# One load of the rows of a pair into five places, for the first norm and for the residual, and new orders of work on all engines

**Trace summary.** The page is one execution under the profiler, slowest core; times in us unless marked ns, Lnnn a source line. Parts: engine busy times, 40 slices in busy tenths (PEclk is TensorE's granted clock), DMA queues, the critical chain, the costliest instruction groups (busy, mean ns, idle before and its releaser), DMA issues. The chain is left out here.

```text
span 768.9 us, 21760 instructions
## 1 busy us (share of the span) xinstructions
PE 644.1 (84%) x7947; PEld 522.4 (68%) x7947; DVE 555.7 (72%) x1612; ACT 551.6 (72%) x1347; POOL 504.3 (66%) x612
## 2 busy tenths in 40 slices
PE   2599297799999999998999989765419999999994
PEld 2599264588888788877788778654306777776774
DVE  6885356578999999997999979885445665555651
ACT  0977156699999888887899879763237777676770
POOL 7846513477778888988889887877541454454455
PEclk9799789899999999999999999997559999999998
DMA  8964539999989999998999888976126577766333
GB/s 287 235 171 94 166 66 156 148 162 174 157 160 166 164 174 163 180 169 154 166 159 188 173 151 150 172 125 121 45 55 154 122 160 156 155 117 107 57 35 36
DMA packets 286970, 110.55 MB, mean 144 GB/s; under 512 B 242350, under 2 KB 282011, under 8 KB 286608
## 3 DMA queue, kind: packets, MB, share of 16 engines
q1 hardware_dynamic: 275600, 98.42, 68.1%
q0 software_dynamic: 11264, 10.74, 8.4%
HBM read 34.29 MB, written 24.15 MB: 76 GB/s over the span
## 5 line engine op out<-in xcount | busy, mean ns | idle before, releaser
L1873 POOL DMA_INDIRECT out<-y,tok x56 | 89.3, 1594 | 106.2 <-DVE y L1846 105.3
L1531 POOL TENSOR_TENSOR pp<-p,pp 128x384 f16<-128x384 f32 x144 | 129.7, 915 | 29.5 <-ACT pp L1381 27.1
L1854 DVE TENSOR_TENSOR h<-g,h 128x432 f16<-128x432 f32 x96 | 58.4, 608 | 84.8 <-ACT h L1815 84.4
L692 PE MATMUL pj<-xt,wqkvh 128*128 128x256 f16 x648 | 110.3, 281 | 6.8 <-DVE qk L912 5.3
L912 DVE SCALAR_TENSOR_TENSOR qk<-pj,qk 128x512 f16<-128x512 f32 x108 | 73.6, 682 | 23.0 <-ACT qk L1346 23.0
L1580 POOL DMA_INDIRECT xg_d<-rows,sli x64 | 65.2, 1018 | 34.3 <-DVE sli L1196 19.4
L692 PE MATMUL pj<-xt,wqkvl 128*128 128x256 f16 x432 | 85.1, 280 | 0.0
L1381 ACT ACTIVATE pp<-p 128x384 f16<-128x384 f32 x144 | 73.9, 540 | 10.0 <-DMA pt<-pp 9.8
L1363 ACT ACTIVATE p<-sps,nm 128x144 f32<-128x144 f32 (+1 forms) x216 | 66.8, 397 | 17.6 <-POOL pp L1531 17.3
L1346 ACT ACTIVATE qk<-pj 128x512 f16<-128x512 f32 x108 | 68.2, 631 | 15.3 <-PE pj L692 14.6
L1363 ACT ACTIVATE p<-ptp,nm 128x144 f32<-128x144 f32 (+1 forms) x216 | 68.1, 423 | 12.8 <-DVE nm L883 11.6
(11 more groups left out here) (245 smaller groups left out, 2094.2 us busy)
## 6 DMA issues: line engine op xcount, KB each, us to landing
stage<-in_L_ffn_w SPq DMA_DIRECT2D x16, 384.0 KB, 5.8
xg_d<-zbuf SPq DMA_DIRECT2D x8, 588.0 KB, 6.6
stage<-in_L_ffn_w SPq DMA_DIRECT2D x8, 576.0 KB, 5.0
vi<-vimg_d SPq DMA_DIRECT2D x96, 32.5 KB
stage<-in_L_ffn_w SPq DMA_DIRECT2D x16, 192.0 KB, 5.7
hin<-in_txt SPq DMA_DIRECT2D x16, 192.0 KB
hres<-in_txt SPq DMA_DIRECT2D x16, 192.0 KB, 4.2
out<-h SPq DMA_DIRECT2D x16, 192.0 KB
```

The source lines that it names most:

```text
L692: mm = pe.matmul(bank[:, t * 256:(t + 1) * 256], (wqkvh, wqkvl)[w][:, b, c:c + P], xt[:, q, e, :], start=i == 0, stop=i == 4)
L1531: g.tensor_tensor(pl[:, u % NPB, :, :], p32[:, u % 2, :, IT:SEQ], ph[:, u % NPB, :, :], ALU.subtract).then_inc(S["pll"], 1)
L1854: v.tensor_tensor(h16[:, par, 1, m, c], g32[:, q % 2, :], h16[:, par, 0, m, c], ALU.subtract).then_inc(S["hld"], 1)
L1873: g.indirect_dma_start(out, bass.IndirectOffsetOnAxis(ap=tok[0:n, 1 - par, u, :], axis=0), y2[0:n, 1 - par, u, :], None, compute_op=ALU.ad ...
```

**Timings so far.**

- median of 3 runs: 773.08 us
- the profiled execution, its own time: 770.93 us
- its span: 768.9 us
- PE busy: 644.1 us (84%)
- DVE busy: 555.7 us (72%)
- ACT busy: 551.6 us (72%)
- POOL busy: 504.3 us (66%)
- first and last residual (DVE) start at: 161.0 and 546.6 us
- DMA moved: 110.55 MB

**Task.**

```python
h = _L0_tok_ref(x, ...)                    # patches -> rows, (32, 16, 192)
h = jnp.concatenate([h, txt], axis=1)      # (32, 144, 192)
# 12 heads of 64, causal softmax((Q K + mask) / 8) V, then W_O
h = h + _L0_attn_ref(_layernorm(h), W_Q, W_K, W_V, W_O)
# 8 experts, the best 2 of each row, capacity 864 rows per expert, gelu, hidden size 768
h = h + _L0_ffn_ref(_layernorm(h), Wr, w1, b1, w2, b2)
```

**Change tried.**

`hres` and its load are gone. The single load goes into one of five places, two in `hin` and three in the idle w2 part of `stage[:, 1]`, and waits for the residual of five pairs earlier instead of the norm of two pairs earlier. With that the order of the pieces in the lists of all engines was written anew, both for the repeating step and for the last one. In the repeating step, for instance, the ScalarE cast `high_x` of a pair moved from the end of one step to the start of the next, `rowmax(·, 0)` of VectorE moved from the start of a step to the end of the step before, and the transposes of SP moved by one place or two. The amount of arithmetic is the same.

```diff
         hin = sb("hin", [P, 2, 2, D], F32, att)
-        hres = sb("hres", [P, 2, 2, D], F32, att)
...
+
+        def h_in(p):
+
+            i = p % 5
+            if i < 2:
+                return hin[:, i, :, :]
+            c = 3 * FF + (i - 2) * 2 * D
+            return stage[:, 1, c:c + 2 * D].rearrange("p (j n) -> p j n", j=2)
 
...
             if s < TAIL:
+                item(1, 7)
                 pv(2, 3)
-                item(1, 7)
-                scores(1, 1)
                 item(1, 8)
                 merge(3, 1)
+                item(1, 9)
+                scores(1, 1)
                 pv(2, 4)
-                item(1, 9)
                 transpose_x(0)
                 pv(2, 5)
                 scores(1, 2)
...
                 pv(2, 6)
                 pv(2, 7)
                 item(0, 2)
+                scores(1, 3)
                 count(4)
-                scores(1, 3)
                 item(0, 3)
                 item(0, 4)
+                scores(0, 0)
                 transpose_r(3)
                 pv(1, 0)
                 pv(1, 1)
                 item(0, 5)
                 router(3)
-                scores(0, 0)
+                item(0, 6)
                 merge(2, 0)
-                item(0, 6)
                 pv(1, 2)
             else:
-                pv(2, 3); item(1, 7); merge(3, 1); scores(1, 1); item(1, 8); pv(2, 4); pv(2, 5); scores(1, 2)
-                count(4); item(1, 9); transpose_x(0); pv(2, 6); pv(2, 7); item(0, 0); item(0, 1); scores(1, 3)
-                item(0, 2); pv(1, 0); item(0, 3); pv(1, 1); item(0, 4); scores(0, 0); pv(1, 2); item(0, 5); pv(1, 3)
-                transpose_r(3); item(0, 6); item(0, 7); router(3); scores(0, 1); scores(0, 2); pv(1, 4); pv(1, 5)
-                merge(2, 0); merge(2, 1); scores(0, 3); pv(1, 6); pv(1, 7); count(3); transpose_r(2); item(0, 8)
-                pv(0, 0); router(2); pv(0, 1); merge(1, 0); item(0, 9); pv(0, 2); pv(0, 3); merge(1, 1); count(2)
-                pv(0, 4); pv(0, 5); pv(0, 6); pv(0, 7); transpose_r(1); router(1); merge(0, 0); merge(0, 1); count(1)
+                pv(2, 3); item(1, 7); scores(1, 1); item(1, 8); merge(3, 1); pv(2, 4); pv(2, 5); transpose_x(0)
+                scores(1, 2); item(1, 9); item(0, 0); pv(2, 6); pv(2, 7); scores(1, 3); count(4); item(0, 1); pv(1, 0)
+                item(0, 2); pv(1, 1); transpose_r(3); item(0, 3); router(3); scores(0, 0); pv(1, 2); pv(1, 3)
+                item(0, 4); item(0, 5); merge(2, 0); item(0, 6); pv(1, 4); pv(1, 5); scores(0, 1); scores(0, 2)
+                merge(2, 1); item(0, 7); count(3); pv(1, 6); pv(1, 7); item(0, 8); scores(0, 3); pv(0, 0); pv(0, 1)
+                transpose_r(2); router(2); pv(0, 2); pv(0, 3); merge(1, 0); item(0, 9); merge(1, 1); pv(0, 4)
+                pv(0, 5); pv(0, 6); pv(0, 7); count(2); transpose_r(1); router(1); merge(0, 0); merge(0, 1); count(1)
                 transpose_r(0); router(0); count(0)
...
                 for j in range(2):
-                    ch.done(v.bn_stats(bst[:, j, :], hin[:, q, j, :]), "bst")
+                    ch.done(v.bn_stats(bst[:, j, :], h_in(p)[:, j, :]), "bst")
...
-                    v.tensor_scalar(xn[:, j, :], hin[:, q, j, :], mv[:, j, 0:1], rstd[:, j:j + 1], ALU.subtract, ALU.mult).then_inc(S["xna"], 1)
+                    v.tensor_scalar(xn[:, j, :], h_in(p)[:, j, :], mv[:, j, 0:1], rstd[:, j:j + 1], ALU.subtract, ALU.mult).then_inc(S["xna"], 1)
...
                 wait(v, "wod", 2 * p + 2)
-                wait(v, "hres_ld", 16 * (p + 1))
+                wait(v, "hin_ld", 16 * (p + 1))
                 wait(v, "outd", stored(p))
-                v.scalar_tensor_tensor(h1[:, :, :], po[:, 0:2 * D].rearrange("p (j n) -> p j n", j=2), 1.0 / WS, hres[:, q, :, :],
+                v.scalar_tensor_tensor(h1[:, :, :], po[:, 0:2 * D].rearrange("p (j n) -> p j n", j=2), 1.0 / WS, h_in(p),
...
             if s < TAIL:
                 top_at(4)
-                rowmax(1, 0)
-                rowmax(1, 1)
+                place_img(6, 2)
                 low(1, 6)
                 place_img(5, 0)
+                shift(4)
                 chosen(4)
+                total(4)
+                inv(2, 1)
+                rowmax(1, 1)
+                norm(2, 1)
+                inv_total(4)
+                low(1, 7)
                 keep_k(1)
-                low(1, 7)
-                one_hot(4)
-                inv(2, 1)
-                place_img(5, 1)
-                norm(2, 1)
-                rowmax(1, 2)
-                low(1, 8)
-                total(4)
-                marks(4)
                 residual(3)
                 stats2(3)
-                stats(-1)
-                inv_total(4)
+                next_ids(5)
...
             if s < TAIL:
+                cast_i(2, 7)
+                cast(2, 6)
+                high_x(0)
+                cast(2, 7)
+                exp_r(4)
+                high_a(2, 0)
+                high(1, 7)
                 exps(1, 0)
-                high(1, 7)
-                put_k(0, 0)
                 exps(1, 1)
+                high_a(2, 1)
                 high(1, 8)
-                exp_r(4)
+                cast(1, 0)
+                high(1, 9)
                 cast_i(1, 0)
                 cast_i(1, 1)
-                cast(1, 0)
-                high_a(2, 1)
                 cast(1, 1)
-                high(1, 9)
                 evac_x(0)
                 exps(1, 2)
                 exps(1, 3)
                 high(0, 0)
+                cast(1, 2)
+                high_a(2, 2)
                 cast_i(1, 2)
                 cast_i(1, 3)
-                cast(1, 2)
+                high(0, 1)
+                put_k(0, 0)
                 cast(1, 3)
-                high(0, 1)
-                high_a(2, 2)
                 high_r(3)
                 high(0, 2)
                 exps(1, 4)
+                exps(1, 5)
...
             if s < TAIL:
+                low_i(2, 7)
                 low_p(2, 6)
                 low_p(2, 7)
+                low_a(2, 0)
                 send(5, 1, 0)
-                send(5, 1, 1)
                 low_x(0)
+                low_p(1, 0)
                 low_i(1, 0)
                 low_i(1, 1)
-                low_p(1, 0)
                 low_p(1, 1)
-                low_a(2, 0)
+                send(5, 1, 1)
+                low_a(2, 1)
                 inv_h(3)
-                low_a(2, 1)
+                low_p(1, 2)
                 low_i(1, 2)
                 low_i(1, 3)
-                low_p(1, 2)
                 low_p(1, 3)
...
                     return
-                wait(sp, "xna", 2 * (p - 1))
+                wait(sp, "h1d", p - 4)
                 wait(sp, "hin_ld", 16 * p)
-                sp.dma_start(hin[:, q, :, :], h_of(p)).then_inc(S["hin_ld"], 16)
-
-            def load_res(off):
-                p, q = s - off, (par + off) % 2
-                if not live(p):
-                    return
-                wait(sp, "h1d", p - 1)
-                wait(sp, "hres_ld", 16 * p)
-                sp.dma_start(hres[:, q, :, :], h_of(p)).then_inc(S["hres_ld"], 16)
+                sp.dma_start(h_in(p), h_of(p)).then_inc(S["hin_ld"], 16)
 
             def load_vi(off, j):
...
             if s < TAIL:
-                load_vi(2, 1)
-                turn_p(2, 2)
                 load_h(-1)
                 turn_p(2, 3)
+                store_v(1)
+                store_h(3)
                 load_vi(1, 0)
-                store_h(3)
-                load_res(2)
-                store_v(1)
                 turn_p(1, 0)
                 turn_a(2, 0)
+                load_vi(1, 1)
                 turn_p(1, 1)
                 turn_a(2, 1)
+                turn_p(1, 2)
             else:
-                turn_p(2, 2); load_vi(2, 1); turn_p(2, 3); load_res(2); turn_a(2, 0); turn_p(1, 0); load_vi(1, 0)
-                turn_p(1, 1); turn_a(2, 1); load_res(1); store_h(3); turn_p(1, 2); load_vi(1, 1); turn_p(1, 3)
-                load_vi(0, 0); turn_p(0, 0); turn_a(1, 0); turn_p(0, 1); store_h(2); load_vi(0, 1); turn_a(1, 1)
-                turn_p(0, 2); turn_p(0, 3); turn_a(0, 0); turn_a(0, 1); store_h(1); load_res(0); store_h(0)
+                turn_p(2, 3); load_vi(1, 0); turn_p(1, 0); turn_a(2, 0); load_vi(1, 1); turn_p(1, 1); store_h(3)
+                turn_p(1, 2); turn_a(2, 1); turn_p(1, 3); turn_a(1, 0); turn_p(0, 0); load_vi(0, 0); turn_p(0, 1)
+                store_h(2); turn_a(1, 1); load_vi(0, 1); turn_p(0, 2); turn_p(0, 3); turn_a(0, 0); turn_a(0, 1)
+                store_h(1); store_h(0)
```

More of the change, by code:

```diff
@@ L575, in build @@
         selt = sb("selt", [P, 4, NE, 8], F32, att)
-        names = """hin_ld hres_ld stat rst xna xnh x16r xtp xte pjd pjh pjl sd mxd exd phd phi pli pll ptt0 ptt1 pvd
+        names = """hin_ld stat rst xna xnh x16r xtp xte pjd pjh pjl sd mxd exd phd phi pli pll ptt0 ptt1 pvd
```

(157 more changed lines are left out.)

**Predicted.** TensorE was taken to bound the kernel where the change acts, first by being full, then by the chain that feeds it. The sum was 773 - 2 (repeating steps) - 2 (draining) = 769 us, range 760 to 777 us.

**Outcome.** New time over old: 1.0051, so slower.

The changed kernel took 777.07 us (median of 20 runs, 773.80 to 780.62), the kernel before 772.89 us (20 runs, 770.52 to 777.88). The ratio is 1.0051 with a 95% interval of 1.0035 to 1.0067: the change made the kernel slower by 0.5%, about 4 us. The profiled execution took 777.21 us, with a span of 775.4 us, 6.5 us above the profiled span of before.

A forecast was written before the change was run, and what follows sets the result against it.

The forecast's parts named there:

- The second load gives nothing measurable by going: Text and image row loads: removing 16 loads of 192 KB and two more, awaited by no engine, gives nothing measurable.
- New orders return 2 us in the repeating steps: Repeating steps: of 8.6 to 27 us TensorE idle time at most, new orders at the same load may return 2 us.
- The draining returns 2 us, as the router's pieces come earlier: Draining: router pieces for pairs 1 to 3 come a few places earlier, against 16.7 us of cast waits; 2 us taken.
- The experts' stage stays: Experts' stage: its time was claimed to stay, adding nothing to the sum.
- The strongest way to the other side: Repeating steps: cast of normed rows reaches TensorE's transposes late, 0.6 us in each of 13 steps, 8 us, giving 781 us.

**Why the prediction was wrong.**

The forecast was 769 us and faster; measured were 777.07 us, with 772.89 us for the kernel before (ratio 1.0051, 1.0035 to 1.0067).

**The main cause.** The new lists put small VectorE operations behind runs of GpSimd instructions that hold what these operations need. In the profile of the changed kernel, eight operations on 4 to 16 numbers per partition lasted 2.1 to 3.5 us instead of about 0.15 us, each until 0.03 to 0.05 us after GpSimd's gapless run of `tensor_tensor` instructions had ended; in the kernel before such operations lasted 1.5 us at most in these steps. They stand ahead of the VectorE casts that free TensorE's banks of v, so that TensorE waited 7.0 us in 8 waits for these casts, where the kernel before has no such wait; eleven repeating steps became 6.9 us longer (261.4 instead of 254.5 us). Two pairs of runs show that these waits cost time and not only accompany it. The changed kernel with two of the small operations moved ahead took 778.73 us (ratio to the kernel before 1.0084), as the wait moved on to the next one; with that next one, an add of a constant to two numbers per partition, also split into two operations of one number each, it took 768.15 us (0.9969). And in the kernel before, one needless add of a constant tile per step, which waits 3.1 us behind such a run in ten steps, took 788.32 us; a reduction of equal length at the same place 770.08 us.

How much of the 6.9 us the waits explain is less certain. With all but two of the long waits gone the eleven steps took 257.8 us: 3.6 us came back there, and 3.4 us did not. Two waits of 3.1 us are left in them, and the new orders may cost something of their own; no run separates the two.

The Trainium skill's page SBUF — State Buffer, section Who interferes with whom, says that VectorE shares one pair of SBUF ports with GpSimd, that it contends for it with an operation that has two SBUF inputs and in the two-port modes, and that whoever issues first has the pair for the whole instruction while the other blocks. The trace agrees with who waits (an add of two SBUF tiles 3.1 us, a reduction of one 0.15 us), but not with for how long: here the wait lasted not for one instruction (0.9 us) but through as many as five, for 3.1 us, to the end of their run. The Trainium skill's page VectorE: DVE Perf Modes, section Mode 2×_2P, says that in this mode a one-source operation in SBUF is split in half along its outermost dimension and each read port takes one half; that agrees with the add to two numbers, which waited up to 2.9 us, and the one on one number, which took at most 148 ns.

**Point by point.**

- The second load gives nothing measurable by going: right. With the single load alone in the kernel before, 771.15 us against 771.86 us, ratio 0.9995 (0.9975 to 1.0014). TensorE waited neither for the load nor for its queue.
- New orders return 2 us in the repeating steps: this is the step that failed, in size and in sign. They lost 6.9 us in the profiled execution; two other kernels with the old orders, one with the single load and one with the needless reduction, took 255.5 and 254.9 us for these steps, so it is more than noise. The estimate was made from TensorE's idle time and took the pieces of the other engines as fixed in length. They are not: in the eleven steps the same 768 VectorE instructions were busy for 242.2 instead of 232.5 us.
- The draining returns 2 us, as the router's pieces come earlier: about right. The stretch from residual 13 to residual 17 (the VectorE instruction that adds a pair's attention to its rows, pairs counted from 0) became 1.6 us shorter (87.6 instead of 89.2 us), and TensorE's waits for the GpSimd cast of the router's rows fell from 16.7 to 9.9 us. The gain is small but repeats: this stretch took 88.6 to 90.4 us in the four profiled kernels with the old last list and 85.2 to 87.6 us in the five with the new one. How 6.8 us less of these waits became 1.6 us is not shown.
- The experts' stage stays: right; from the last residual to the end 221.9 us instead of 222.3 us, and the wait for the gathered rows 16.8 instead of 17.5 us.
- The strongest way to the other side was given as 0.6 us in each repeating step, from the cast of the normed rows that comes too late for TensorE's transposes. Per step the size came out (6.9 us in eleven steps is 0.63 us each), by luck, since the mechanism did not: TensorE waited at these transposes once, for 1.7 us, for GpSimd's low part of the rows.
- The range ended at 777 us, and the median lies just outside of it. Slower by over 0.3%, which is what came, had a chance of 0.20, for a reason other than the one found.

What stays open is how the profiled execution's remaining 1.6 us ahead of residual 2 arise. Other executions with nearly the same front part differ by more there (residual 2 at 200.44 us in the kernel before with a reduction added, 202.95 us in the kernel before), so nothing is read from it. It also stays open why the wait lasts to the end of the run, and whether a short gap would end it: no run was broken up on purpose.

**What to carry to other kernels.**

When lists of work are rewritten, the lengths of VectorE's smallest operations belong to the order as much as the waits do: look for one whose duration is many times that of its other executions, and see whether it ends with a run of GpSimd instructions. Such an operation is harmless where slack follows and costly ahead of one that frees a bank. Moving it may hand the wait to the next one of its kind; here two operations on one number each in place of one on two took it away, and the kernel's ratio to the kernel before fell from 1.0084 to 0.9969. A reduction, with its one SBUF input, did not wait where an add of two did.

**What the runs showed of the hardware that was not expected.**

- A small VectorE operation with two SBUF inputs, or a copy or add of a constant in SBUF on two or more numbers per partition, can wait for the whole of a gapless run of GpSimd `tensor_tensor` instructions: 3.28 us behind five instructions, 2.51 us behind five (the wait began in the first of them), 3.11 us behind five. A reduction in the place of the needless add did not wait (at most 161 ns in 36 executions in two kernels). The profile books the wait as busy time of VectorE, and the list of waits does not name it.
- A constant added to 128x2 float32 numbers in SBUF waited up to 2.9 us; to 128x1, twice as many operations at the same place took 135 to 148 ns each.
- Ten waits of 3.1 us put into VectorE, which is busy for 72% of the span, cost 18.2 us of 770. They lengthened its busy time by 21.7 us, since shorter waits behind them went away, so most of what was added went into the end, though the engine has slack on average.
- Two kernels with a needless add (780.58 us) and a needless reduction (782.04 us) at the same place took nearly the same time, since in the second one another small operation took over the wait.
